# Transposes moved from TensorE to SBUF-to-SBUF DMA, the opening shared by two engines, residual loads on the sync queue

**Trace summary.** One profiled execution on the slowest core, in us unless ns is written; L12 is line 12 of the kernel. 1 busy time (PEld: TensorE's weight loads), 2 busy tenths in 40 slices (PEclk: granted clock), 3 DMA queues, 4 the chain that ended last, 5 costly groups with the idle time before them and its releaser, 6 DMA issues.

```text
span 2150.6 us, 24424 instructions; the slowest of 8 cores (2142.1 to 2150.6 us)
## 1 busy us (share of the span) xinstructions
PE 2022.8 (94%) x9858; PEld 936.7 (44%) x9858; DVE 850.2 (40%) x920; ACT 748.2 (35%) x658; POOL 91.2 (4%) x167
## 2 busy tenths in 40 slices
PE   0489998999999999999999999999996999989998
PEld 0145554444444444444444444444442444434444
DVE  7676660644450000033333444333330211437674
ACT  1677763333331111154444444444430000112321
POOL 0000000000000000000000000000000211100000
PEclk9999999999999999999999999999997999999999
DMA  9677788222226444113131322213149745433341
GB/s 317 251 185 198 184 186 134 46 40 39 40 31 126 79 79 79 59 35 69 35 69 35 69 45 59 59 45 69 35 72 187 223 150 173 159 132 137 138 157 79
DMA packets 48144, 231.33 MB, mean 108 GB/s; under 512 B 5792, under 2 KB 5920, under 8 KB 32544
## 3 DMA queue, kind: packets, MB, share of 16 engines
q0 software_dynamic: 19088, 99.63, 25.3%
q1 hardware_dynamic: 28944, 130.14, 17.0%
HBM read 218.21 MB, written 85.98 MB: 141 GB/s over the span
## 4 chain that ended last, share of the span: by engine, by line
PE 90%; DMA 4%; DVE 3%; issue 1%; ACT 1%; DVEq 0%; SPq 0%; ACTq 0%; POOLq 0%
PE pp L474 32%; PE pp L456 25%; PE pp L396 20%; PE pp L484 11%; DMA xs<-s_x 2%; PE pp L379 1%; DMA s_x<-xs 1%; DVE wf L799 1%; DVE wsum L760 1%; DMA s_x<-x 1%; ACT wq L606 1%; PE pp L387 1%; DMA wf<-WfT 1%; DVE sm L706 0%; ACT y L562 0%
## 5 line engine op out<-in xcount | busy, mean ns | idle before, releaser
L474 PE MATMUL pp<-u,wgt 128*128 128x512 bf16 x3200 | 690.8, 379 | 0.0
L456 PE MATMUL pp<-znT,wp 128*128 128x512 bf16 x2560 | 555.1, 380 | 5.8 <-ACT znT L586 5.8
L474 PEld LDWEIGHTS pp<-u,wgt 128*128 128x128 bf16 x3200 | 313.1, 98 | 377.5
L456 PEld LDWEIGHTS pp<-znT,wp 128*128 128x128 bf16 x2560 | 250.8, 98 | 309.2 <-issue 9.0
L396 PE MATMUL pp<-wq,xqT 128*128 128x512 bf16 x1024 | 230.9, 383 | 17.0 <-ACT wq L606 17.0
L396 PE MATMUL pp<-wr,xqqT 128*128 128x512 bf16 x1024 | 224.8, 381 | 1.2 <-DVE xs L853 1.2
L837 DVE TENSOR_SCALAR ge<-ge 128x1024 f32<-128x1024 f32 x40 | 27.8, 694 | 404.8 <-ACT ge L658 404.8
L396 PEld LDWEIGHTS pp<-wq,xqT 128*128 128x128 bf16 x1024 | 98.9, 99 | 136.3 <-issue 27.3
L484 PE MATMUL pp<-wo,gatB 128*128 128x512 bf16 x640 | 141.6, 384 | 17.4 <-DVE xs L853 17.4
L839 DVE SCALAR_TENSOR_TENSOR ti<-ti,u 128x1024 f32<-128x1024 f32 x40 | 49.0, 1226 | 268.1 <-ACT ti L663 268.1
L396 PEld LDWEIGHTS pp<-wr,xqqT 128*128 128x128 bf16 x1024 | 99.9, 98 | 120.0 <-issue 3.5
(11 more groups left out here) (87 smaller groups left out, 1335.3 us busy)
## 6 DMA issues: line engine op xcount, KB each, us to landing
wgt<-WG POOLq DMA_DIRECT2D x20, 1280.0 KB, 10.7
wp<-WP POOLq DMA_DIRECT2D x40, 512.0 KB, 6.2
x<-xN SPq DMA_DIRECT2D x16, 1024.0 KB, 6.8
wf<-WfT SPq DMA_DIRECT2D x16, 1024.0 KB, 29.8
s_x<-x SPq DMA_DIRECT2D x16, 1024.0 KB, 12.2
s_x<-vbo POOLq DMA_DIRECT2D x16, 1024.0 KB, 14.0
xs<-s_x POOLq DMA_DIRECT2D x64, 256.0 KB, 3.8
s_x<-xs SPq DMA_DIRECT2D x64, 256.0 KB, 3.7
```

Of the source, the lines that this page charges most:

```text
L456: mm = pe.matmul(M.pp[n % 4][:, q * 512:(q + 1) * 512], M.wp[b % 4][:, i * 128:(i + 1) * 128], M.znT[:, o:o + 512], start=(i == 0), stop=( ...
L474: mm = pe.matmul(M.pp[m % 4][:, q * 512:(q + 1) * 512], M.wgt[b % 2][:, k:k + 128], M.u[c][:, o:o + 512], start=(c == 0), stop=(c == KH - 1))
```

**Starting point.**

| | before |
|---|---|
| device time, median of 3 | 2150.49 us |
| time of the profiled execution | 2152.19 us |
| its span, slowest core | 2150.6 us (cores 2142.1 to 2150.6) |
| TensorE matmul busy | 2022.8 us (94%) |
| VectorE, ScalarE busy | 850.2 us (40%), 748.2 us (35%) |
| alpha's total ready; last sign conversion ends | 64.3 us; 105.3 us |
| first feed-forward matmul; first stage ends | 76.8 us; 341.9 us |
| output projection begins; second stage begins | 1594.8 us; 1901.5 us |
| TensorE waits in the output projection for `xs` additions | 21.4 us, longest 17.4 us |
| TensorE wait for the third tile in the second stage | 7.4 us |
| DMA engines busy, 220 to 345 us | 0.83, 181 GB/s |
| DMA engines busy, 1940 to 2130 us | 0.35, 133 GB/s |

**Computes.**

```python
def ffn(x, weight):
    alpha = jnp.maximum(jnp.mean(jnp.abs(weight)), EPS)
    w_q = clip(round(weight / alpha), -1, 1)
    beta = jnp.maximum(jnp.max(jnp.abs(x), axis=-1, keepdims=True) / 127.0, EPS)
    x_q = clip(round(x / beta), -127, 127)
    return jnp.einsum('bsi,oi->bso', x_q, w_q) * alpha * beta

def rglru(x):
    left = jax.nn.gelu(x @ Wl + bl)
    conv = causal_depthwise_conv4(x @ Wr + br) + conv_b
    r, i = sigmoid(conv @ Wa + ba), sigmoid(conv @ Wi + bi)
    a = exp(-8.0 * softplus(-lam) * r)
    right = scan(h = a * h + sqrt(max(1 - a * a, 1e-12)) * i * conv)
    return (left * right) @ Wo + bo

x = x + 0.5 * ffn(layernorm(x))
x = x + rglru(layernorm(x))
x = x + 0.5 * ffn(layernorm(x))
```

**Change tried.**

`xq` and `zn` are turned by a transposing DMA from SBUF to SBUF, issued by the sync queue; the identity, the PSUM tile for transposes and the copies out of it are gone, so that PSUM rotates over four tiles, the ramp runs four halves, and the output projection has eight PSUM halves instead of six. One `y` buffer is left, `xqT` has three. In the opening the weight loads are issued by ScalarE, the absolute sums go half to VectorE and half to ScalarE, three tiles instead of two are quantised there, and VectorE makes two of the 16 ternary blocks alone. The residual loads move from GpSimd's queue to the sync queue, where a load waits for the store ahead of it. In the second stage three tiles are quantised within the output projection, and the last half tile is finished and stored in two pieces. The diff, cut:

```diff
 def sync_program(sp, M, S):
     def load_x(f, j):
...
+    def turn_xq(f, j):
+        sp.wait_ge(S.xq_done, 16 * f + j + 1)
+        if j >= 3:
+            sp.wait_ge(S.mm_pair, 32 * f + 2 * (j - 3) + 2)
+        out = M.xqT[f][j % 3][:].rearrange("p (c t) -> p c t", t=128)
+        sp.dma_start(out=out, in_=M.xq[f][:], transpose=True).then_inc(S.xq_turned, 16)
+
+    def turn_zn(j):
+        sp.wait_ge(S.zn_done, j + 1)
+        out = M.znT[:].rearrange("p (c t) -> p c t", t=T)[:, :, rows(j)]
+        sp.dma_start(out=out, in_=M.zn[:], transpose=True).then_inc(S.zn_turned, 16)
 
     load_x(0, 0)
     load_x(0, 1)
-    for c in range(KD):
-        sp.dma_start(out=M.wf[c][:], in_=M.WfT[rows(c), :]).then_inc(S.wf_in[c], 16)
...
+    load_x(0, 2)
+    sp.dma_start(out=M.vecs[:, 0:NVEC], in_=M.vec).then_inc(S.vec_in, 16)
+    for j in range(3):
+        turn_xq(0, j)
+    sp.wait_ge(S.wf_in[KD - 1], 16)
+    load_x(0, 3)
+    load_x(0, 4)
     for c in range(KD):
...
+    turn_xq(0, 3)
     for j in range(NTL):
         store_x(0, j)
...
+        if 2 <= j < NTL - 2:
+            turn_xq(0, j + 2)
+        turn_zn(j)
+        if j + NX < NTL:
+            load_x(0, j + NX)
...
+    def load_xs(n):
+        tb, os = wo_tile(n)
+        if n >= 4:
+            sp.wait_ge(S.xs_st[n % 4], 16 * (n // 4))
+        sp.dma_start(out=M.xs[n % 4][:],
+                     in_=M.s_x1[rows(tb), os * 512:(os + 1) * 512]).then_inc(S.xs_in[n % 4], 16)
...
     for n in range(64):
...
         sp.dma_start(out=M.s_x2[rows(tb), os * 512:(os + 1) * 512],
                      in_=M.xs[n % 4][:]).then_inc(S.xs_st[n % 4], 16)
...
+        if n in (41, 43, 45):
             sp.wait_ge(S.wo_mm, 40)
...
+            load_x(1, (n - 41) // 2)
+        if n in (48, 52):
+            turn_xq(1, (n - 48) // 4)
+        if n + 4 < 64:
+            load_xs(n + 4)
     sp.wait_ge(S.wo_mm, 64)
...
+    load_x(1, 3)
+    turn_xq(1, 2)
+    load_x(1, 4)
+    turn_xq(1, 3)
...
 def tensor_program(pe, M, S):
...
     def ramp(f):
-        pe.wait_ge(S.tx_ev, 32 * f + 4)
...
+        pe.wait_ge(S.xq_turned, 16 * (16 * f + 2))
         for c in range(KD):
...
-            for j, h in ((0, 0), (0, 1), (1, 0)):
-                ffn_mm(f, j, h, c)
...
+            for j in range(2):
+                for h in range(2):
+                    if f == 1 and c == 0:
+                        pe.wait_ge(S.wo_ev, 58 + 4 * j + 2 * h)
+                    ffn_mm(f, j, h, c, 0)
+                    mm = ffn_mm(f, j, h, c, 1)
...
+    def ffn_tile(f, j):
+        pe.wait_ge(S.xq_turned, 16 * (16 * f + j + 1))
+        for h in range(2):
+            pe.wait_ge(S.ev_pair, 32 * f + 2 * j + h - 3)
...
-    for n in range(6, 64):
+    pe.wait_ge(S.g_out, 40)
+    for n in range(8, 64):
...
-        pe.wait_ge(S.wo_ev, n - 5)
+        pe.wait_ge(S.wo_ev, n - 7)
...
 def scalar_program(a, M, S):
...
+    def sum_abs(c, k, lo):
+        a.wait_ge(S.wf_in[c], 16)
...
+        a.activation(out=M.junk[:, lo:], in_=M.wf[c][:, lo:], func=AF.Abs,
+                     accum_out=M.wsum[:, k:k + 1]).then_inc(S.wsa, 1)
...
+    for c in range(KD):
+        a.dma_start(out=M.wf[c][:], in_=M.WfT[rows(c), :]).then_inc(S.wf_in[c], 16)
     a.wait_ge(S.consts, 5)
-    for j in (0, 1):
-        rstd(j)
-        center(0, j)
-        scale(0, j)
+    rstd(0)
+    center(0, 0)
+    sum_abs(1, 1, 0)
+    scale(0, 0)
...
 def vector_program(v, M, S):
...
     for c in range(KD):
         v.tensor_scalar(M.wf[c][:], M.wf[c][:], misc(M, RA), C32, ALU.mult, ALU.add).then_inc(S.wv, 1)
...
+        if c in MADE:
+            v.wait_ge(S.wv, c + 1)
+            then(v.tensor_scalar(M.wf[c][:], M.wf[c][:], C32 - 1.0, C32 + 1.0, ALU.max, ALU.min))
+            wait_wq(v, S, (c - 1) // 2)
+            v.tensor_scalar(M.wq[0][c][:], M.wf[c][:], -C32, None, ALU.add).then_inc(S.wqm, 1)
```

More of the change, by code:

```diff
@@ L19 @@
 NTL = T // 128
-NX = (5, 4)
+NX = 5
+MADE = (6, 11)
 C32 = float(np.float32(1.5 * 2.0 ** 23))
@@ L82, in allocate @@
     x1 = [at("x%d" % i, D, F32, 132 + 8 * i) for i in range(5)]
-    y1 = [at("y%d" % i, D, F32, 180 + 8 * i) for i in range(2)]
+    y1 = at("y", D, F32, 180)
+    M.junk = at("junk", D, BF16, 192)
     xq1 = at("xq", D, BF16, 196)
     M.zn = at("zn", D, BF16, 200)
-    xqT1 = [at("xqT%d" % i, D, BF16, 172 + 4 * i) for i in range(2)]
+    xqT1 = [at("xqT%d" % i, D, BF16, kb) for i, kb in enumerate((172, 176, 188))]
     M.znT = at("znT", KD * T, BF16, 64)
@@ L150, in allocate @@
     S.wqd = sem("wqd")
+    S.wqm = sem("wqm")
+    S.wsa = sem("wsa")
     S.wq_st = sem("wq_st")
-    S.x_in = (sems("xa_in", 5), sems("xb_in", 4))
-    S.x_st = (sems("xa_st", 5), sems("xb_st", 4))
+    S.x_in = (sems("xa_in", NX), sems("xb_in", NX))
+    S.x_st = (sems("xa_st", NX), sems("xb_st", NX))
     S.bn_done = sem("bn_done")
@@ L220, in wo_tile, with wait_wq @@
     return (n, 0) if n < 16 else ((n - 16) // 3, 1 + (n - 16) % 3)
+def wait_wq(eng, S, c):
+    if c in MADE:
+        eng.wait_ge(S.wqm, MADE.index(c) + 1)
+    else:
+        eng.wait_ge(S.wqd, c + 1 - sum(d < c for d in MADE))
 def sync_program(sp, M, S):
     def load_x(f, j):
-        s = j % NX[f]
         src = M.xN if f == 0 else M.s_x2
-        sp.dma_start(out=M.x[f][s][:], in_=src[rows(j), :]).then_inc(S.x_in[f][s], 16)
+        if j >= NX:
+            sp.wait_ge(S.x_st[f][j % NX], 16 * (j // NX))
+            if f == 0:
+                sp.wait_ge(S.zn_done, j - NX + 1)
+        if f == 1:
+            wait_x2(sp, S, j)
+        sp.dma_start(out=M.x[f][j % NX][:], in_=src[rows(j), :]).then_inc(S.x_in[f][j % NX], 16)
@@ L229, in store_x @@
     def store_x(f, j):
-        s = j % NX[f]
         dst = M.s_x1 if f == 0 else M.OUT
         sp.wait_ge(S.ev_pair, 32 * f + 2 * j + 2)
-        sp.dma_start(out=dst[rows(j), :], in_=M.x[f][s][:]).then_inc(S.x_st[f][s], 16)
+        sp.dma_start(out=dst[rows(j), :], in_=M.x[f][j % NX][:]).then_inc(S.x_st[f][j % NX], 16)
+    def turn_xq(f, j):
[4 more added lines that the diff above has]
+        sp.dma_start(out=out, in_=M.xq[f][:], transpose=True).then_inc(S.xq_turned, 16)
@@ L268, in sync_program @@
         load_left(b)
+    def load_xs(n):
[4 more added lines that the diff above has]
+                     in_=M.s_x1[rows(tb), os * 512:(os + 1) * 512]).then_inc(S.xs_in[n % 4], 16)
+    sp.wait_ge(S.bo_acc, 16 * NTL)
+    sp.wait_ge(S.g_out, 2 * KH)
+    for n in range(4):
+        load_xs(n)
     for n in range(64):
@@ L274, in sync_program @@
                      in_=M.xs[n % 4][:]).then_inc(S.xs_st[n % 4], 16)
-        if n in (42, 45):
-            j = 0 if n == 42 else 1
+        if n in (41, 43, 45):
             sp.wait_ge(S.wo_mm, 40)
-            wait_x2(sp, S, j)
-            load_x(1, j)
-    sp.wait_ge(S.wo_mm, 64)
[L281 to L284, removed]
-        store_x(1, j)
[L286 to L291, removed]
+            load_x(1, (n - 41) // 2)
[3 more added lines that the diff above has]
+            load_xs(n + 4)
+    sp.wait_ge(S.wo_mm, 64)
+    load_x(1, 3)
+    turn_xq(1, 2)
+    load_x(1, 4)
+    turn_xq(1, 3)
+    for j in range(NTL - 1):
+        store_x(1, j)
+        if 2 <= j < NTL - 2:
+            turn_xq(1, j + 2)
+        if j + NX < NTL:
+            load_x(1, j + NX)
+    for k, (a, b) in enumerate(((0, 1024), (1024, 1536), (1536, 2048))):
+        sp.wait_ge(S.ev_pair, 63 + k)
+        sp.dma_start(out=M.OUT[rows(15), a:b], in_=M.x[1][0][:, a:b]).then_inc(S.x_st[1][0], 16)
+    for i in range(NX):
+        sp.wait_ge(S.x_st[1][i], 96 if i == 0 else 48)
     sp.wait_ge(S.wq_st, 16 * KD)
@@ L318, in gpsimd_program @@
         add_bo(j)
-    po.wait_ge(S.xq_done, NTL)
+    po.wait_ge(S.xq_turned, 16 * NTL)
+    po.wait_ge(S.mm_pair, 30)
     for b in (1, 2, 3):
@@ L349, in gpsimd_program @@
     po.dma_start(out=M.wo[1][:], in_=M.WO[1]).then_inc(S.wo_in[1], 16)
-    po.wait_ge(S.bo_acc, 16 * NTL)
     po.wait_ge(S.g_out, 2 * KH)
-    for n in range(4):
-        load_xs(n)
     for k in (2, 3):
@@ L356, in gpsimd_program @@
     po.wait_ge(S.wq_st, 16 * KD)
[L357 to L366, removed]
+    for c in range(5):
+        load_wr(c)
+    po.wait_ge(S.wo_mm, 16)
+    for c in range(5, 9):
+        load_wr(c)
@@ L367, in gpsimd_program @@
+    po.wait_ge(S.wo_mm, 40)
+    for c in range(9, 12):
+        load_wr(c)
     po.wait_ge(S.wo_mm, 64)
-    load_wr(14)
-    load_wr(15)
+    for c in range(12, KD):
+        load_wr(c)
 def tensor_program(pe, M, S):
[L373 to L399, removed]
+    def ffn_mm(f, j, h, c, q):
+        o = h * 1024 + q * 512
+        return pe.matmul(M.pp[(2 * j + h) % 4][:, q * 512:(q + 1) * 512],
+                         M.xqT[f][j % 3][:, c * 128:(c + 1) * 128], M.wq[f][c][:, o:o + 512],
+                         start=(c == 0), stop=(c == KD - 1))
@@ L401, in ramp @@
     def ramp(f):
-        pe.wait_ge(S.tx_ev, 32 * f + 4)
+        pe.wait_ge(S.xq_turned, 16 * (16 * f + 2))
         for c in range(KD):
             if f == 0:
```

(264 more changed lines are left out.)

67 lines of the change are left out of this document (16 added, 51 removed).

**Outcome.** New time over old: 1.0412, so slower.

The changed kernel takes 2240.43 us against 2150.6 us for the kernel before, a ratio of 1.0412 (95% interval 1.0386 to 1.0438): 90 us slower, where 48 us won were forecast and 2,138 us was the upper bound. In the profiled execution the slowest core's span is 2236.7 us (cores 2212.8 to 2236.7), the execution's own time 2238.57 us.

What follows compares the result with a forecast made beforehand. TensorE was taken to bound the kernel, busy 2022.8 of 2150.6 us. Terms 18 + 2 + 26 - 8 + 10 = 48 us won gave 2,102 us, range 2,066 to 2,138.

Steps and rivals of the forecast that it cites:

- 10 us won in the opening: Opening: normalisation begins late behind ScalarE's weight loads, against fewer sign conversions and a fuller ramp; 10 us won net.
- 8 lost in the rest of the first feed-forward stage: First feed-forward stage: DMA, not TensorE, sets a pitch of 16.2 us per tile; 14 x 0.6 = 8 us lost.
- 18 from its waits: Output projection: TensorE's 21.4 us wait for late residual loads shrinks with their own queue and eight PSUM halves; 18 us won.
- 2 from transposes outside the feed-forward stages: Outside the feed-forward stages: three transposes leave TensorE; 2 us won.
- 26 in the second stage: Second feed-forward stage: 14 transposes 13 us, third tile's wait 7.4, ramp of four pairs 4, split last tile 2; 26 won.
- 1.6 us of the DMA engines' time for one transpose: First feed-forward stage: each of two transposes, half a store's bytes, adds an estimated 1.6 us to 12.9 us DMA work.
- strongest way to the other side: Both feed-forward stages: a transpose of some 15 us or more makes 28 tiles wait 3 us each; 2,190 us; slower 0.11.
- a queue of their own: Output projection: residual loads get their own queue, which with eight PSUM halves counts 18 us won.

**Why the prediction was wrong.**

**The account.** By stretches of the slowest core the forecast was 10 us won in the opening, 8 lost in the rest of the first feed-forward stage, 20 won from there through the output projection (18 from its waits, 2 from transposes outside the feed-forward stages) and 26 in the second stage. Measured were 5 lost, 54 lost, 50 lost and 23 won: 86 us lost in all.

**The main cause: transposes and accumulating DMAs in the same stage.** In the first feed-forward stage every tile of the changed kernel puts a load, a store, an accumulating bias DMA and two transposes on the DMA engines. They are full (share 1.04 from 220 to 345 us), the transpose of the quantised tile lands after a median of 17.5 us, and a tile takes 19.4 us instead of 15.6 us. With the 16 accumulations left out the kernel took 2163.43 us instead of 2238.57 us; with the same 16 moved into the projections, no work left out, 2163.78 us, 82 us less than the changed kernel timed beside it (2246.15 us). In both, the first stage ran at TensorE's 13.8 us a tile. That is 75 to 82 us, of a loss of 88.

**The step that failed there: the transpose was sized at half of what it takes.** The prediction had the mechanism: DMA and not TensorE would set the pitch of the first stage. But it took 1.6 us of the DMA engines' time for one transpose, as half a store's bytes, on top of the 12.9 us of a tile before (0.83 of 15.6 us), so 12.9 + 2 x 1.6 gave 16.2 us per tile and 8 us lost. In the second stage, in 120 us with the same eight stores and six loads, the DMA share went from 0.33 to 0.57 with nine transposes: 0.24 x 120 / 9, an estimated 3.2 us for one. With this the prediction's own sum is 12.9 + 6.4 = 19.3 us, and 19.4 us were measured; 14 tiles at 3.8 us more are 53 of the 54 us lost. The accumulation is the largest item of that sum: an estimated 7.1 us of the engines' time each (0.381 of 200 us for 11.18 MB, or 10.7 of them), more than both transposes. Without it a tile's DMA work fits into TensorE's 13.8 us (share 0.86).

**The same 19.4 us as a chain.** There is one buffer for the quantised tile: VectorE can't write the next until the transpose has landed, and the next transpose can't start before that. 18.1 to 19.4 us of transpose and 1.2 us of quantising are as long as the tile. The sync queue is no freer: issuing a tile's two transposes, its load and its store takes it 19.0 us. So the engines' work, the buffer and the queue come to nearly the same time when the engines are full, and no run tells apart which ends last: a second buffer, or another order on the queue, was not tried. The prediction's strongest way to the other side, a transpose of some 15 us or more, is what happened, in one stage only; it was priced at 3 us a tile in both stages and 2,190 us, and slower had a chance of 0.11.

**The output projection lost 50 us where 18 us won were counted.** The prediction counted a queue of their own for the residual loads, but they share the sync queue with the stores, and the wait between the two was put at nothing. On that queue the load of residual block n+4 waits for the store of block n, so the next store can't be issued until that one has landed. Before the change the same wait stood on GpSimd's queue (233.7 us in 51 waits) and held back no store. One block takes the store's landing (3.6 to 4.0 us in the rows shown) and some 0.5 us of issue, 4.3 to 4.5 us there and 4.8 us in the mean of 57 blocks (1726.24 to 2000.91 us), and TensorE makes a block in 20 matmuls, 4.3 us. The backlog of the start, when one store took 34 us while the DMA engines were full (share 0.98 from 1685 to 1720 us), is never worked off, and TensorE waits 35.5 us in the stage and 32.9 us behind it. With the load waiting for the store one block older, the stretch from the gates' start to the second stage took 987.3 us instead of 1047.7 us. Even so it is only 10 us shorter than before the change (997.4 us), and TensorE still waits 16.4 us: the residual loads are off the weights' queue, but they share the DMA engines with them (share 0.94 from 1682 to 1720 us in that run).

**The opening lost 5 us where 10 us won were counted.** Issuing 16 loads held ScalarE until 34.5 us, as forecast from the 26.89 us for which twelve had held the sync queue, but that wasn't what bound. The first transpose lands only at 67 us, when the weight loads have let go of the DMA engines (share 0.96 up to 64 us, 0.50 from there to 90 us), and until then VectorE stands before quantising the second tile with its sums undone. With the weight loads on GpSimd's queue the transpose was issued at 26.5 instead of 45.3 us, landed at 67 us all the same, and alpha's total came at 88.8 instead of 89.7 us. The matmuls behind the ramp (the first half tiles, run as the weight blocks come) begin at 128.3 us with 28 half tiles left, against 116.2 us with 29 before: at 6.91 us each, 5 us lost. The prediction left the transpose out of the opening's chain.

**What was right.** The second stage: 26 us won were counted, and 23 us (21.2 and 1.8) were measured, some 1 us of it because six of its matmuls had run between the waits before. TensorE lost its transposes and was 28.1 us less busy, although its granted clock in the first stage was lower (0.93 from 220 to 345 us, where it was busy for 100.6 of 125 us; 1.00 before, when it was busy throughout). And the direction holds once both conflicts are gone: with the accumulations left out and the older store waited for, the kernel took 2109.09 us, 42 us less than before. With the accumulations moved and the older store waited for, which would keep all the work, it was not run.

**What to carry to other kernels.**

Before work moves from an engine to DMA, look at the DMA share of the stage that receives it and add the new transfer at the engines' time that a transfer of its kind is measured to take, not by its bytes: here 3.2 us instead of 1.6 us for each of two made 19.4 us a tile out of the 16.2 us counted. When the engines fill up, the landing gets later too: a transfer that lands in 5.6 us in one stage took 17.5 us in another. If its landing gates a single buffer, that latency becomes the pitch. Work whose result is needed only much later, like the accumulations here, can go where the engines have room. On an in-order queue, let a load wait for a store that is one step older, so that the wait is over when the queue comes to it.

**What the runs showed of the hardware.**

- A transposing DMA of 0.5 MB from SBUF to SBUF has packets of some 250 bytes by estimate: the kernel's packets under 512 bytes rose by 99,872 for 48 transposes, 2,081 each. In the second stage it lands after 5.6 us where a store of 1 MB takes 4.4 us. The Trainium skill, "Advanced Engine Details and Errata", section "X-Bar Transpose (TRN2)", says that such transposes are as fast as regular DMAs; this trace doesn't agree, since half the bytes took longer. By the engines' time it is an estimated 3.2 us, against 2.8 us for a plain load or store of 1 MB in that stage before the change (0.321 of 120 us for 14 of them); a plain copy from SBUF to SBUF is not in this case.
- An accumulating DMA of 1 MB into HBM took an estimated 7.1 us of the engines' time in the changed kernel's first stage and 6.2 us before the change (0.363 of 160 us for 9.83 MB, 140 to 300 us), more than twice a plain transfer of its size.
- Issuing a transposing DMA holds the sync queue: 4.0 us each in the second stage, 15.2 us in the median among the 16 of the first. Everything behind it in that queue's order waits too.
- With the DMA engines full, the cores scatter. The first stage's last matmul started over a range of 31, 25, 28 and 12 us on the eight cores in the four profiles with the accumulations beside the transposes, of 3 to 6 us in the three without, and of 2 us in the kernel before. The metric takes the slowest.
- Why the transpose of `xq` lands so late isn't settled: its landing went from 8.8 to 17.5 us with the accumulations, while the store's went from 8.4 to 16.3 us, so both about doubled. The place in the queue goes with it: the transpose of `zn`, of the same size and issued right behind the other, landed after 8.7 us, while the transpose of `xq` is issued right behind a load and a store of 1 MB each. No run changed that order.
